# A fused attention and lookup-weight FFN kernel on eight cores: normed rows first, early down products, a norm as x * r + s, biases on semaphores of their own, and wo's load behind the query copies

## The chip, the cores and the metric

The kernel runs on the 8 cores of one Trainium2 chip. Each core takes 2 of the 16 batch rows and runs the same program; nothing is exchanged between cores. The metric is the device time in microseconds of the slowest core. Each core has TensorE (PE, matmuls into PSUM), VectorE (DVE), ScalarE (ACT), GpSimd (POOL) and SyncE (SP, which issues DMAs). Every engine works through its own instruction list in order, and engines wait for each other on semaphores.

## The reference

```python
x = x + tanh(g_xattn[0]) * xattn(layernorm(x), ctx, mask)      # x: 16 x 112 x 512, ctx: 16 x 375 x 512
x = x + tanh(g_ffn[0]) * ffn(layernorm(x))

def xattn(hs, at, mask):                                       # 16 heads of 32
    q, k, v = hs @ Wq.T + bq, at @ Wk.T + bk, at @ Wv.T + bv   # split into heads
    scores = where(mask > 0.5, clip(q @ k.T / sqrt(32), -50, 50), -1e4)
    probs = softmax(clip(scores, -50, 50)); probs = probs / (probs.sum(-1) + 1e-8)
    delta = clip(residual_scale, 0, 0.3) * ((probs @ v) @ Wo.T + bo)
    return (delta - mean(delta)) / sqrt(var(delta) + 1e-5) * ln_gamma + ln_beta

def ffn(x):                                                    # 512 -> 1376 -> 512
    gate, up = x @ lut[gate_idx].T, x @ lut[up_idx].T          # 16-entry lookup table
    return (silu(gate) * up) @ lut[down_idx].T
```

All arithmetic is in float32. The three FFN matrices arrive as 16-bit indices into a table of 16 floats and are expanded into float32 on the chip.

## The kernel before

**The expansion.** The indices of a core form one matrix of 128 rows and 16640 columns: eleven tiles j = 0 to 10, each with the columns of gate, up and down. It is cut into 18 chunks: 0 of 512 columns, 1 to 15 of 1024, 16 of 512, 17 of 256. A chunk takes three engines. ACT makes four folds (`fold`, L552) and three masks (`mask_out`, L559 and L562). POOL makes six leaves (`make`, L886): two from the indices and four from ACT's folds. DVE picks between leaves under the masks in three copies: two double ones of 2 x 1024 columns (`pick_both`, L732) and one single (`pick`, L745). After the third pick the chunk's columns are weights. A double pick needs the mask of its level and the leaf that POOL makes from a fold of ACT.

**The attention and the rest** are interleaved with that. PE's work is an order written out by hand, `ORDER`: hs0 and hs1 (transposes of the normed rows), q0 to q3 (query projections), k*bm* and v*bt* (keys and values), r (value bias spread over rows), s*bi* (scores), pv*bg* (probabilities times values), o*b* (output projection), xn*b* (transposes of the rows normed a second time), f*j* (gate and up of tile j for batch row 0 alone, for the first five tiles). `_plan` gives each unit one of four PSUM banks, the one used longest ago (scores take a pair); a unit waits until the previous user of its bank has been emptied.

ACT, DVE and POOL run the chunk loop and count slots: 7 in a chunk for ACT, 3 for DVE, 6 for POOL. `ACT_AT`, `DVE_AT` and `POOL_AT` say after which slot each other step is taken. A step taken there is waited for, and all that stands behind it on the engine waits too: "hs0": 4 puts the copy of hs0 behind ACT's third operation of chunk 0's round. The steps of DVE are stats and norm (row statistics and first norm), the clips of the scores, the evacuation of pv, values, ln*b*0 to ln*b*5 (residual norm), the early products f*j* and hid*j*. POOL's are root (variance to reciprocal deviation of the first norm), consts, affine, beta*b* and ln*b*0 to ln*b*5, of which the last (L911) writes the second norm, xn, as (x - mean) * rstd.

**After the units** PE runs `gate_up(0)`, then `gate_up(j)` and `down(j-1)` in turn, then `down(10)`. A `gate_up` waits until the chunks with its columns are picked (`expanded`); `down(j)` waits for hid*j* on DVE and adds into two banks, one for each batch row. For j < 5 `gate_up` has only batch row 1 to do, as f*j* did row 0, but `down(j)` does both rows. At the end DVE adds the residual (L861) and SP stores.

**SP's queue** before: lut, x, wq, bq, bk, wk, ctx0, wv, ctx1, then bv, mask, two gates and res on one semaphore, gamma, beta and bo on another, then wo, then a wait for q3's copy and eight copies of the queries into a block layout (`q_placed`), which the first scores need. POOL issues the index loads on a queue of its own.

Of the kernel before, what the change touches and what calls it, by code (L numbers as in the profile page):

```python
# [12 lines left out]
KT = H // P  # L13
# [47 lines left out]
LAST = []  # L61
DOUBLES = TT * NG // 2
EARLY = 5

ORDER = (
    "hs0 hs1 q0 q1 q2 q3 k00 k01 r k02 v00 v01 k03 v02 s00 k10 s01 k11 pv00 s02 k12 s03 pv01 k13 s04 v10 s05 v11 "
    "v12 s10 pv02 pv03 s11 o0 pv10 s12 s13 pv11 xn0 s14 s15 pv12 pv13 f0 o1 f1 f2 f3 f4 xn1").split()

ACT_AT = {"hs0": 4, "hs1": 4, "q0": 6, "q1": 9, "q2": 10, "q3": 11, "k00": 14, "k01": 15, "k02": 17, "k03": 27,
# [4 lines left out]
DVE_AT = {"stats": 1, "norm": 1, "r": 10, "v00": 11, "v01": 12, "v02": 14, "clip00": 14, "clip01": 16,  # L74
# [6 lines left out]
POOL_AT = {"root": 3, "consts": 18, "affine": 30, "beta0": 30, "beta1": 33, "ln00": 58, "ln01": 58, "ln02": 58,  # L81
    "ln03": 60, "ln04": 60, "ln05": 60, "ln10": 67, "ln11": 67, "ln12": 67, "ln13": 69, "ln14": 69, "ln15": 69}


def _plan():
    last = [None] * BANKS
    age = [-1] * BANKS

    def unit(name):
        if name.startswith("s"):  # L90
            place = min(((0, 1), (2, 3)), key=lambda pair: max(age[bank] for bank in pair))
        else:
            place = (min(range(BANKS), key=lambda bank: age[bank]),)
        names = [n for n, _ in UNITS]
        BEFORE[name] = sorted({last[bank] for bank in place if last[bank]}, key=names.index)
        UNITS.append((name, place[0]))
        for bank in place:
            last[bank] = name
            age[bank] = len(UNITS)
        LAST[:] = last  # L100
    for name in ORDER:
        unit(name)
# [40 lines left out]
def flamingo_kernel(nc, ins, out):  # L143
# [10 lines left out]
    with top:  # L154
# [89 lines left out]
        w_loaded = {n: sem(f"{n}_loaded") for n in ("wq", "wk", "wv", "wo")}  # L244
        lut_loaded = sem("lut_loaded")
        consts_loaded = sem("consts_loaded")
        biases_loaded = sem("biases_loaded")
        rows_loaded = sem("rows_loaded")
        idx_loaded = [sem(f"idx_loaded{i}") for i in range(SLOTS)]
        q_placed = sem("q_placed")  # L250
# [29 lines left out]
        hid_done = sem("hid_done")  # L280
        down_mm = sem("down_mm")
        y_done = sem("y_done")
        CONSTS = 5
        LN, LN_POOL = 6, 6

        def first_of(j):

# [68 lines left out]
        with nc.Block() as block:  # L356

            @block.sync
            def _(sp):
                sp.dma_start(lut[:, 0:LUT], ins["lut"]).then_inc(lut_loaded, 16)  # L360
                sp.dma_start(x[:], ins["x"].rearrange("(b s) h -> s b h", b=B)).then_inc(x_loaded, 16)
                sp.dma_start(wq, ins["wq"]).then_inc(w_loaded["wq"], 16)
                sp.dma_start(bq[:], ins["bq"]).then_inc(biases_loaded, 16)
                sp.dma_start(bk[:], ins["bk"]).then_inc(biases_loaded, 16)
                sp.dma_start(wk, ins["wk"]).then_inc(w_loaded["wk"], 16)
                sp.dma_start(ctx[0], ins["ctx"][0]).then_inc(ctx_loaded[0], 16)
                sp.dma_start(wv, ins["wv"]).then_inc(w_loaded["wv"], 16)
                sp.dma_start(ctx[1], ins["ctx"][1]).then_inc(ctx_loaded[1], 16)
                for tile, name in ((bv[:], "bv"), (mask[:], "mask"), (gates[:, 0:1], "g_xattn"), (gates[:, 1:2], "g_ffn"),
                                   (res[:, 0:1], "res")):  # L370
                    sp.dma_start(tile, ins[name]).then_inc(consts_loaded, 16)  # L371
                for tile, name in ((gamma, "gamma"), (beta, "beta"), (bo, "bo")):
                    sp.dma_start(tile[:], ins[name]).then_inc(rows_loaded, 16)
                sp.dma_start(wo[:], ins["wo"]).then_inc(w_loaded["wo"], 16)

                emptied(sp, f"q{KT - 1}")
                sp.wait_ge(pool_set, MASKS + 3)
                for b in range(B):
                    for j in range(HG):
                        rows = slice(j * HD, (j + 1) * HD)  # L380
                        sp.dma_start(q_blk[rows, b, :, j % 2 * S:(j % 2 + 1) * S], q_t[rows, :, b, :]).then_inc(q_placed, 16)
                for b in range(B):
                    sp.wait_ge(y_done, b + 1)
                    sp.dma_start(out[b], y[b][:]).then_inc(y_stored, 16)
                sp.wait_ge(y_stored, 16 * B)

            @block.tensor
            def _(pe):
# [22 lines left out]
                def attention_unit(name):  # L411
# [10 lines left out]
                            pe.wait_ge(w_loaded["wv"], 16)  # L422
                        project(name, lambda k: ctx[b][:, k, t * TP:(t + 1) * TP], lambda k: wv[:, k, :], TP, H)
                    elif kind == "r":
                        pe.wait_ge(consts_loaded, 16 * CONSTS)
                        to = begin(name)
                        for k in range(KT):
                            mm = nc.tensor.matmul(to[0:TP, k * P:(k + 1) * P], bv[:, k:k + 1].broadcast_to([P, TP]), ident[:],
# [93 lines left out]
                def down(j):  # L522

                    at, w = TCOL[j] + 2 * KT * JW[j], JW[j]
                    expanded(pe, at + H)
                    pe.wait_ge(hid_done, j + 1)
                    if j == 0:
                        emptied(pe, f"f{EARLY - 1}")
                        for part in (2, 3):
                            emptied(pe, LAST[part])  # L530
                    for b in range(B):
                        left = early_hid[j] if b < first_of(j) else hid[j % 2][0:w, b * S:(b + 1) * S]
                        mm = nc.tensor.matmul(bank[2 + b][0:S, 0:H], left,  # L533
                                              weights[0:w, at:at + H], start=(j == 0), stop=(j == JT - 1))
                        mm.then_inc(down_mm, 1)

                for name, _ in UNITS:
                    attention_unit(name)
# [7 lines left out]
            def _(act):  # L546
# [18 lines left out]
                def copy_out(name):  # L565
# [299 lines left out]
            def _(pool):  # L865
# [22 lines left out]
                def ln(b, k):  # L888
# [155 lines left out]
```

## Time and profile before

| | |
|---|---|
| time, median of 3 runs | 182.37 us (182.2 to 182.38) |
| time of the profiled execution | 182.81 us |
| its span, first to last instruction, on the slowest core | 180.0 us (the cores: 179.1 to 180.0) |
| mean granted clock of TensorE | 0.959 to 0.972 of full speed |
| busy: ACT, PE, DVE, POOL | 147.6, 146.0, 143.7, 140.6 us |

The profile is of one execution on the slowest core, with times from the start of its span. The median is 0.44 us below the profiled execution's own time. A row of the timeline gives the start, the time to the end of the last instruction in it, the engine, the line, the operation, what it writes and reads, the count, and in brackets how long the engine stood idle before it and what ended that wait. Instructions of one engine overlap slightly, so a step between starts is a little shorter than a duration.

### The profile page before, as it was taken

Reading aid. Unit: us, or ns where it says so; the run is one execution under the profiler, and the core shown is the slowest. Engines: PE = TensorE matmul, PEld = TensorE weight load, DVE = VectorE, ACT = ScalarE, POOL = GpSimd, SP = SyncE. Lnnn points to the kernel's source line nnn. Section 1 sums busy time; section 2 is a strip of 40 time slices with the busy share of each in tenths; the row PEclk is TensorE's granted clock in tenths of the full one; section 3 lists DMA queues with packets and bytes.
Section 4 is the critical chain, followed back from the end, with each engine's and each line's share of the span. In section 5 each row is a group of like instructions: output and inputs, shape, how many; then the busy total and the mean of one; then the engine's idle time right before and its main releaser. Section 6 shows DMA issues by size and latency. Waiting matters only on the chain.

```text
span 180.0 us, 2687 instructions; the slowest of 8 cores (179.1 to 180.0 us)
## 1 busy us (share of the span) xinstructions
PE 146.0 (81%) x968; PEld 99.2 (55%) x968; DVE 143.7 (80%) x147; ACT 147.6 (82%) x186; POOL 140.6 (78%) x152
## 2 busy tenths in 40 slices
PE   0030999999997999897975679993899999999991
PEld 0030895545454664446444555692877677777750
DVE  4755555679967899999999879998576978979942
ACT  3257699899999999999966498983779999999920
POOL 6499587799999968868887339489696999899810
PEclk9999999999999999999999789999589999999999
DMA  4999995991015001500150000033000410100003
GB/s 98 233 177 291 265 276 184 302 126 30 4 16 102 0 4 10 106 0 4 11 109 0 0 4 0 4 38 78 0 0 0 66 26 0 16 0 0 0 0 102
DMA packets 5392, 12.07 MB, mean 67 GB/s; under 512 B 2627, under 2 KB 2883, under 8 KB 4868
## 3 DMA queue, kind: packets, MB, share of 16 engines
q0 software_dynamic: 1440, 4.26, 15.5%
q1 hardware_dynamic: 3940, 7.65, 14.1%
q8 instruction: 7, 0.11, 0.2%
q14 instruction: 5, 0.04, 0.1%
HBM read 15.25 MB, written 0.46 MB: 87 GB/s over the span
## 4 chain that ended last, share of the span: by engine, by line
ACT 31%; PE 28%; DVE 10%; DMA 9%; SPq 8%; issue 6%; POOL 6%; DVEq 0%; POOLq 0%; ACTq 0%
ACT ring L552 14%; PE bank_pair L517 14%; DMA res<-in_res 9%; PE bank_pair L533 8%; ACT mask_ps L559 7%; DVE expanded_to L732 6%; SPq L371 5%; ACT bank_pair L586 4%; ACT mask_ps L562 3%; PE bank_pair L399 3%; POOL delta L911 2%; PE bank_pair L454 2%; POOL expanded_to L886 1%; DVE prob L667 1%; DVE inv_den L752 1%
## 5 line engine op out<-in xcount | busy, mean ns | idle before, releaser
L886 POOL TENSOR_SCALAR ring<-ring,slope,height 128x1024 f32<-128x1024 f32 (+2 forms) x72 | 79.9, 1115 | 22.7 <-ACT ring L552 22.3
L732 DVE COPY_PREDICATED expanded_to<-mask_ps,ring 128x2048 f32<-128x2048 int32 (+2 forms) x36 | 81.5, 2265 | 18.5 <-POOL ring L886 11.4
L552 ACT ACTIVATE ring<-idx,corner 128x1024 f32<-128x1024 uint16 (+2 forms) x72 | 75.2, 1064 | 8.3 <-DMA idx<-in_idx 8.3
L399 PE MATMUL bank_pair<-expanded_to 128*128 128x375 f32 (+1 forms) x112 | 42.7, 532 | 0.0
L886 POOL TENSOR_SCALAR expanded_to<-idx,pair_step,pair_base 128x1024 f32<-128x1024 uint16 (+2 forms) x36 | 39.6, 1106 | 3.0 <-DMA idx<-in_idx 2.6
L559 ACT ACTIVATE mask_ps<-idx,minus 128x1024 int32<-128x1024 uint16 (+2 forms) x36 | 37.2, 1033 | 0.3 <-DVE expanded_to L732 0.2
L517 PEld LDWEIGHTS bank_pair<-hs_t,expanded_to 128*128 128x128 f32 (+1 forms) x176 | 29.9, 210 | 6.7 <-issue 5.5
L517 PE MATMUL bank_pair<-hs_t,expanded_to 128*128 128x112 f32 (+2 forms) x176 | 31.8, 340 | 1.3 <-ACT hs_t L596 0.8
L399 PEld LDWEIGHTS bank_pair<-expanded_to 128*128 128x128 f32 (+1 forms) x112 | 20.6, 189 | 18.5 <-issue 11.7
L745 DVE COPY_PREDICATED expanded_to<-mask_ps,expanded_to 128x1024 f32<-128x1024 int32 (+2 forms) x18 | 21.9, 1214 | 1.8 <-ACT mask_ps L562 1.2
L562 ACT ACTIVATE mask_ps<-idx,minus 128x1024 int32<-128x1024 uint16 (+2 forms) x18 | 18.6, 1033 | 2.5 <-DVE expanded_to L732 2.2
L533 PE MATMUL bank_pair<-expanded_to,q_t 128*112 128x512 f32 (+1 forms) x34 | 16.2, 592 | 0.0
L667 DVE TENSOR_SCALAR prob<-bank_pair 125x896 f32<-125x896 f32 x12 | 13.1, 1089 | 3.4 <-ACT bank_pair L586 3.3
L586 ACT ACTIVATE bank_pair<-bank_pair,mask_bias 125x448 f32<-125x448 f32 x24 | 13.5, 606 | 0.7 <-PE bank_pair L454 0.7
L399 PE MATMUL bank_pair<-hs_t,expanded_to 128*128 128x224 f32 x32 | 8.7, 445 | 4.9 <-ACT hs_t L596 4.9
L405 PE MATMUL bank_pair<-ident,hs 112*128 112x112 f32 x8 | 1.8, 401 | 11.6 <-DVE hs L739 11.6
L399 PEld LDWEIGHTS bank_pair<-hs_t,expanded_to 128*128 128x128 f32 x32 | 7.9, 251 | 5.6 <-issue 5.2
L496 PEld LDWEIGHTS bank_pair<-hs_t,expanded_to 128*128 128x128 f32 x80 | 9.2, 192 | 0.7 <-issue 0.7
L533 PEld LDWEIGHTS bank_pair<-expanded_to,q_t 128*112 128x112 f32 (+1 forms) x34 | 6.0, 177 | 6.1 <-issue 6.1
L496 PE MATMUL bank_pair<-hs_t,expanded_to 128*128 128x112 f32 x80 | 9.3, 276 | 0.0
L454 PE MATMUL bank_pair<-q_blk,expanded_to 64*125 64x224 f32 x48 | 7.2, 433 | 2.2 <-DVEq L800 2.2
L405 PEld LDWEIGHTS bank_pair<-ident,hs 112*128 112x128 f32 x8 | 1.4, 223 | 11.6 <-DVE hs L739 11.6
(88 smaller groups left out, 133.2 us busy)
## 6 DMA issues: line engine op xcount, KB each, us to landing
idx<-in_idx POOLq DMA_DIRECT2D x7, 512.0 KB, 5.2
expanded_to<-in_ctx SPq DMA_DIRECT2D x2, 750.0 KB, 21.9
expanded_to<-in_wq SPq DMA_DIRECT2D x1, 1024.0 KB, 10.9
expanded_to<-in_wk SPq DMA_DIRECT2D x1, 1024.0 KB, 15.1
expanded_to<-in_wv SPq DMA_DIRECT2D x1, 1024.0 KB, 22.3
wo<-in_wo SPq DMA_DIRECT2D x1, 1024.0 KB, 11.5
x<-in_x SPq DMA_DIRECT2D x1, 448.0 KB, 5.0
q_blk<-q_t SPq DMA_DIRECT2D x8, 56.0 KB, 5.4
```

Source lines behind the costliest of these rows:

```text
L399: mm = nc.tensor.matmul(to[0:rows, 0:cols], left(k), right(k), start=(k == 0), stop=(k == KT - 1))
L496: mm = nc.tensor.matmul(to[:, part * S:(part + 1) * S], weights[:, at:at + P], xf_t[:, k, 0, :], start=(k == 0), stop=(k == KT - 1))
L517: mm = nc.tensor.matmul(bank[part][0:w, first * S:ROWS], weights[:, at:at + w], xf_t[:, k, first:B, :].rearrange("p b s -> p (b s)"), star ...
L533: mm = nc.tensor.matmul(bank[2 + b][0:S, 0:H], left, weights[0:w, at:at + H], start=(j == 0), stop=(j == JT - 1))
L552: nc.scalar.activation(leaf_to(n, leaf), chunk_idx(n), ACT.Abs, bias=corner[:, COLUMN[leaf]:COLUMN[leaf] + 1]).then_inc(fold_done, 1)
L559: nc.scalar.activation(to, chunk_idx(n), ACT.Abs, scale=SPREAD[level], bias=minus[:, level:level + 1]).then_inc(mask_set, 1)
L562: nc.scalar.activation(to, chunk_idx(n), ACT.Relu, bias=minus[:, level:level + 1])\
L586: nc.scalar.activation(scores_of(name, c), scores_of(name, c), ACT.Exp, scale=SCORE_SCALE, bias=mask_bias[:, t, b:b + 1]).then_inc(exp_don ...
L667: nc.vector.tensor_scalar(prob[:, own, :].rearrange("p t (a c) -> p t a c", a=2), bank_pair[bank_of(name) // 2][0:TP, :, 0:GC].rearrange(" ...
L732: nc.vector.copy_predicated(both_halves(n), choice.unsqueeze(1).broadcast_to([P, 2, width(n)]), both_leaves(n, ("low_mid", "low_out")[leve ...
L745: nc.vector.copy_predicated(to, choice, other).then_inc(picked, 1)
L886: nc.gpsimd.tensor_scalar(leaf_to(n, leaf), from_, times, plus, ALU.mult, ALU.add).then_inc(leaf_done, 1)
```

## The change

It is one change in several parts.

- **Rows first.** POOL's root moves from slot 3 to slot 1, ahead of chunk 0's leaves; ACT's copies of hs0 and hs1 move from slot 4 to slot 1.
- **Semaphores.** bq, bk and bv get one each. r waits for bv alone, not for res; bk is issued behind ctx0, bv ahead of wv; consts are now 4 loads.
- **Order and slots.** `ORDER` and the three tables are rewritten: k02 goes behind v00, most attention steps come earlier against the expansion (s00 on ACT from slot 30 to 28, clip00 on DVE from 14 to 13, ahead of chunk 4's first pick), xn0 later on ACT (61 to 64), ln03 to ln06 on POOL at 58 to 60 as before, xn1 from 75 to 76, silu0 from 76 to 79.
- **Early down products.** Units d0 to d4 add `down(j)` of batch row 0 for the first five tiles into bank 2: d0 and d1 ahead of xn1, d2 to d4 behind it. `down(j)` then does only row 1 for j < 5.
- **Second norm.** A new small step computes s = -mean * r, and xn is x * r + s.
- **wo.** Its load is issued behind the eight query copies.

```diff
 ORDER = (
-    "hs0 hs1 q0 q1 q2 q3 k00 k01 r k02 v00 v01 k03 v02 s00 k10 s01 k11 pv00 s02 k12 s03 pv01 k13 s04 v10 s05 v11 "
-    "v12 s10 pv02 pv03 s11 o0 pv10 s12 s13 pv11 xn0 s14 s15 pv12 pv13 f0 o1 f1 f2 f3 f4 xn1").split()
+    "hs0 hs1 q0 q1 q2 q3 k00 k01 r v00 k02 k03 v01 v02 s00 k10 s01 k11 s02 pv00 k12 s03 pv01 k13 s04 v10 s05 "
+    "pv02 v11 v12 pv03 s10 s11 o0 pv10 s12 s13 pv11 s14 s15 pv12 xn0 pv13 f0 o1 f1 f2 f3 f4 d0 d1 xn1 d2 d3 d4").split()
...
-        CONSTS = 5
-        LN, LN_POOL = 6, 6
+        CONSTS = 4
+        LN, LN_POOL = 6, 7
...
-                sp.dma_start(bq[:], ins["bq"]).then_inc(biases_loaded, 16)
-                sp.dma_start(bk[:], ins["bk"]).then_inc(biases_loaded, 16)
+                sp.dma_start(bq[:], ins["bq"]).then_inc(bq_loaded, 16)
                 sp.dma_start(wk, ins["wk"]).then_inc(w_loaded["wk"], 16)
                 sp.dma_start(ctx[0], ins["ctx"][0]).then_inc(ctx_loaded[0], 16)
+                sp.dma_start(bk[:], ins["bk"]).then_inc(bk_loaded, 16)
+                sp.dma_start(bv[:], ins["bv"]).then_inc(bv_loaded, 16)
...
-                sp.dma_start(wo[:], ins["wo"]).then_inc(w_loaded["wo"], 16)
 
                 emptied(sp, f"q{KT - 1}")
...
                         sp.dma_start(q_blk[rows, b, :, j % 2 * S:(j % 2 + 1) * S], q_t[rows, :, b, :]).then_inc(q_placed, 16)
+                sp.dma_start(wo[:], ins["wo"]).then_inc(w_loaded["wo"], 16)
...
                     elif kind == "r":
-                        pe.wait_ge(consts_loaded, 16 * CONSTS)
+                        pe.wait_ge(bv_loaded, 16)
...
+                    elif kind == "d":
+                        j, = args
+                        at = TCOL[j] + 2 * KT * JW[j]
+                        expanded(pe, at + H)
+                        emptied(pe, f"f{j}")
+                        if j == 0:
+                            begin(name)
+                        nc.tensor.matmul(bank[DOWN][0:S, 0:H], early_hid[j], weights[:, at:at + H], start=(j == 0),
+                                         stop=False).then_inc(unit_mm, 1)
...
-                    for b in range(B):
+                    for b in range(1 if j < DOWNS else 0, B):
...
+                    elif k == 5:
+                        pool.wait_ge(ln_pool, before + 5)
+                        nc.gpsimd.tensor_scalar(rs[:, 5:6], mv_b[:, b, 1, 0:1], rs[:, 4:5], -1.0, ALU.mult, ALU.mult)\
+                            .then_inc(ln_pool, 1)
                     else:
-                        pool.wait_ge(ln_pool, before + 5)
-                        nc.gpsimd.tensor_scalar(xn[b][:], x1[b][:], mv_b[:, b, 1, 0:1], rs[:, 4:5], ALU.subtract, ALU.mult)\
+                        pool.wait_ge(ln_pool, before + 6)
+                        nc.gpsimd.tensor_scalar(xn[b][:], x1[b][:], rs[:, 4:5], rs[:, 5:6], ALU.mult, ALU.add)\
                             .then_inc(ln_pool, 1)
```

## Rows read from the trace of the kernel before

**Rows 1.** The page: busy time of the engines.

```profile
PE 146.0 (81%) x968; PEld 99.2 (55%) x968; DVE 143.7 (80%) x147; ACT 147.6 (82%) x186; POOL 140.6 (78%) x152
```

**Rows 2.** Timeline of PE, from xn1's transposes to the end.

```profile
125.05 0.67 PE L405 MATMUL bank_pair<-ident,delta 112*128 112x112 f32 x4 [2.75 <-POOL delta L911]
126.56 6.52 PE L517 MATMUL bank_pair<-hs_t,expanded_to 128*128 128x112 f32 x32 [0.84 <-ACT hs_t L596]
...
143.08 1.12 PE L517 MATMUL bank_pair<-hs_t,expanded_to 128*128 128x112 f32 x8 [0.42 <-DVE q_t L814]
...
169.56 3.19 PE L517 MATMUL bank_pair<-hs_t,expanded_to 128*96 128x224 f32 x16
172.58 3.60 PE L533 MATMUL bank_pair<-expanded_to,q_t 128*112 128x512 f32 x8
```

**Rows 3.** Timeline of DVE: the third pick of chunk 16.

```profile
170.14 0.74 DVE L745 COPY_PREDICATED expanded_to<-mask_ps,expanded_to 128x512 f32<-128x512 int32 x1
```

**Rows 4.** Timeline of ACT, first part.

```profile
14.44 1.15 ACT L552 ACTIVATE ring<-idx,corner 128x1024 f32<-128x1024 uint16 x1 [2.91 <-DMA idx<-in_idx]
...
17.14 0.95 ACT L596 ACTIVATE hs_t<-bank_pair 128x448 f32<-128x448 f32 x2
...
21.60 0.45 ACT L578 ACTIVATE q_t<-bank_pair,bq 128x224 f32<-128x224 f32 x1 [1.46 <-PE bank_pair L399]
...
50.56 1.09 ACT L586 ACTIVATE bank_pair<-bank_pair,mask_bias 125x448 f32<-125x448 f32 x2
```

**Rows 5.** Timeline of PE: queries, first keys, first scores.

```profile
18.24 8.66 PE L399 MATMUL bank_pair<-hs_t,expanded_to 128*128 128x224 f32 x32 [4.86 <-ACT hs_t L596]
26.73 5.22 PE L399 MATMUL bank_pair<-expanded_to 128*128 128x375 f32 x16
32.32 1.14 PE L428 MATMUL bank_pair<-ident,bv 128*125 128x128 f32 x8 [0.37 <-DMA res<-in_res]
...
48.74 1.02 PE L454 MATMUL bank_pair<-q_blk,k_t 64*125 64x224 f32 x8
```

**Rows 6.** Line L366, the load of ctx0.

```profile
L366 SPq DMA_DIRECT2D expanded_to<-in_ctx x1: 940/940/940, 3.9 to 3.9; - x1
...
DMA to landing us min/median/max: 19.4/19.4/19.4
```

**Rows 7.** Timeline of DVE: clip00, later waits, the pick behind clip15.

```profile
51.69 1.09 DVE L667 TENSOR_SCALAR prob<-bank_pair 125x896 f32<-125x896 f32 x1 [1.61 <-ACT bank_pair L586]
...
58.94 2.49 DVE L732 COPY_PREDICATED expanded_to<-mask_ps,ring 128x2048 f32<-128x2048 int32 x1 [1.36 <-POOL ring L886]
...
104.08 1.09 DVE L667 TENSOR_SCALAR prob<-bank_pair 125x896 f32<-125x896 f32 x1 [1.28 <-ACT bank_pair L586]
...
106.58 2.55 DVE L732 COPY_PREDICATED expanded_to<-mask_ps,ring 128x2048 f32<-128x2048 int32 x1
```

**Rows 8.** The page: the query copies, KB of each, us to landing.

```profile
q_blk<-q_t SPq DMA_DIRECT2D x8, 56.0 KB, 5.4
```

**Rows 9.** Timeline of ACT around xn1: its waits for PE.

```profile
125.76 0.55 ACT L596 ACTIVATE hs_t<-bank_pair 128x448 f32<-128x448 f32 x1 [2.90 <-PE bank_pair L405]
...
128.61 0.26 ACT L608 ACTIVATE q_t<-bank_pair 128x112 f32<-128x112 f32 x1 [1.30 <-PE bank_pair L517]
...
132.03 0.26 ACT L608 ACTIVATE q_t<-bank_pair 128x112 f32<-128x112 f32 x1 [1.10 <-PE bank_pair L517]
```

**Rows 10.** Timeline of POOL: gamma's scaling, a small norm step, second norm.

```profile
47.98 0.68 POOL L933 TENSOR_SCALAR gamma<-gamma,tanh_g 128x512 f32<-128x512 f32 x1
...
121.98 0.19 POOL L907 TENSOR_SCALAR rs_b<-mv_b 112x1 f32<-112x1 f32 x1
...
122.91 2.08 POOL L911 TENSOR_SCALAR delta<-hs,mv_b,rs_b 112x512 f32<-112x512 f32 x1
```

**Rows 11.** Stretches: busy time of engines, then PEclk (granted), DMA share, GB/s.

```profile
94.00:96.00 2.00, 0.44 (x4) 0.47 (x6) 1.82 (x5) 2.00 (x4) 1.20 (x2) 1.00 0.00 0
...
126.00:128.00 2.00, 1.44 (x7) 1.47 (x8) 0.55 (x1) 1.31 (x2) 2.00 (x3) 0.50 0.00 0
```

More of the change, by code:

```diff
@@ L63 @@
 EARLY = 5
+DOWN = 2
+DOWNS = 5
 ORDER = (
-    "hs0 hs1 q0 q1 q2 q3 k00 k01 r k02 v00 v01 k03 v02 s00 k10 s01 k11 pv00 s02 k12 s03 pv01 k13 s04 v10 s05 v11 "
-    "v12 s10 pv02 pv03 s11 o0 pv10 s12 s13 pv11 xn0 s14 s15 pv12 pv13 f0 o1 f1 f2 f3 f4 xn1").split()
-ACT_AT = {"hs0": 4, "hs1": 4, "q0": 6, "q1": 9, "q2": 10, "q3": 11, "k00": 14, "k01": 15, "k02": 17, "k03": 27,
[4 rows of a table removed]
-DVE_AT = {"stats": 1, "norm": 1, "r": 10, "v00": 11, "v01": 12, "v02": 14, "clip00": 14, "clip01": 16,
[6 rows of a table removed]
-POOL_AT = {"root": 3, "consts": 18, "affine": 30, "beta0": 30, "beta1": 33, "ln00": 58, "ln01": 58, "ln02": 58,
-    "ln03": 60, "ln04": 60, "ln05": 60, "ln10": 67, "ln11": 67, "ln12": 67, "ln13": 69, "ln14": 69, "ln15": 69}
+    "hs0 hs1 q0 q1 q2 q3 k00 k01 r v00 k02 k03 v01 v02 s00 k10 s01 k11 s02 pv00 k12 s03 pv01 k13 s04 v10 s05 "
+    "pv02 v11 v12 pv03 s10 s11 o0 pv10 s12 s13 pv11 s14 s15 pv12 xn0 pv13 f0 o1 f1 f2 f3 f4 d0 d1 xn1 d2 d3 d4").split()
+ACT_AT = {"hs0": 1, "hs1": 1, "q0": 6, "q1": 7, "q2": 9, "q3": 10, "k00": 14, "k01": 14, "k02": 19, "k03": 22,
[4 rows of a table added]
+DVE_AT = {"stats": 1, "norm": 1, "r": 8, "v00": 9, "v01": 13, "v02": 13, "clip00": 13, "clip01": 14,
[6 rows of a table added]
+POOL_AT = {"root": 1, "consts": 24, "affine": 26, "beta0": 28, "beta1": 28, "ln00": 55, "ln01": 55, "ln02": 55,
+    "ln03": 58, "ln04": 58, "ln05": 60, "ln06": 60, "ln10": 67, "ln11": 67, "ln12": 67, "ln13": 69, "ln14": 69,
+    "ln15": 69, "ln16": 69}
 def _plan():
@@ L87, in _plan @@
     age = [-1] * BANKS
+    free = list(range(BANKS))
     def unit(name):
-        if name.startswith("s"):
+        if name == "d0":
+            free.remove(DOWN)
+        if name.startswith("d"):
+            place = (DOWN,)
+        elif name.startswith("s"):
             place = min(((0, 1), (2, 3)), key=lambda pair: max(age[bank] for bank in pair))
         else:
-            place = (min(range(BANKS), key=lambda bank: age[bank]),)
+            place = (min(free, key=lambda bank: age[bank]),)
         names = [n for n, _ in UNITS]
@@ L246, in flamingo_kernel @@
         consts_loaded = sem("consts_loaded")
-        biases_loaded = sem("biases_loaded")
+        bq_loaded = sem("bq_loaded")
+        bk_loaded = sem("bk_loaded")
+        bv_loaded = sem("bv_loaded")
         rows_loaded = sem("rows_loaded")
@@ L362, in _ @@
                 sp.dma_start(wq, ins["wq"]).then_inc(w_loaded["wq"], 16)
-                sp.dma_start(bq[:], ins["bq"]).then_inc(biases_loaded, 16)
-                sp.dma_start(bk[:], ins["bk"]).then_inc(biases_loaded, 16)
+                sp.dma_start(bq[:], ins["bq"]).then_inc(bq_loaded, 16)
                 sp.dma_start(wk, ins["wk"]).then_inc(w_loaded["wk"], 16)
                 sp.dma_start(ctx[0], ins["ctx"][0]).then_inc(ctx_loaded[0], 16)
+                sp.dma_start(bk[:], ins["bk"]).then_inc(bk_loaded, 16)
+                sp.dma_start(bv[:], ins["bv"]).then_inc(bv_loaded, 16)
                 sp.dma_start(wv, ins["wv"]).then_inc(w_loaded["wv"], 16)
                 sp.dma_start(ctx[1], ins["ctx"][1]).then_inc(ctx_loaded[1], 16)
-                for tile, name in ((bv[:], "bv"), (mask[:], "mask"), (gates[:, 0:1], "g_xattn"), (gates[:, 1:2], "g_ffn"),
+                for tile, name in ((mask[:], "mask"), (gates[:, 0:1], "g_xattn"), (gates[:, 1:2], "g_ffn"),
                                    (res[:, 0:1], "res")):
@@ L528, in down @@
                         emptied(pe, f"f{EARLY - 1}")
-                        for part in (2, 3):
-                            emptied(pe, LAST[part])
-                    for b in range(B):
+                        emptied(pe, LAST[DOWN + 1])
+                    for b in range(1 if j < DOWNS else 0, B):
                         left = early_hid[j] if b < first_of(j) else hid[j % 2][0:w, b * S:(b + 1) * S]
@@ L534, in down @@
                                               weights[0:w, at:at + H], start=(j == 0), stop=(j == JT - 1))
-                        mm.then_inc(down_mm, 1)
+                        mm.then_inc(down_mm, B if j < DOWNS else 1)
                 for name, _ in UNITS:
@@ L571, in copy_out @@
                         b, m = args
+                        if b == 0 and m == 0:
+                            act.wait_ge(bk_loaded, 16)
                         nc.scalar.activation(k_t[b][:, m, :], from_[:, 0:T], ACT.Identity, bias=bk[:, m:m + 1])\
@@ L576, in copy_out @@
                         if m == 0:
-                            act.wait_ge(biases_loaded, 16 * 2)
+                            act.wait_ge(bq_loaded, 16)
                         nc.scalar.activation(q_t[:, m, :, :].rearrange("p b s -> p (b s)"), from_[:, 0:ROWS], ACT.Identity,
```

20 rows, old and new, of tables (ACT_AT, DVE_AT) are left out of this document.

## The prediction, as it was made

> **What bounds the kernel now.** I read the page first, then the timelines from the end backwards, then the waits at the start.
>
> The page says that no engine alone is the bound: four are busy for 140.6 to 147.6 us of 180 [rows 1]. So the end is what to look at. From 143.08 on PE has no idle time left; gate_up(10) starts at 169.56, its 16 matmuls issue over 3.02 us, and down(9) and down(10) follow until 176.18 [rows 2]. That looks like a TensorE bound. But the second half of gate_up(10), up, starts at 169.56 + 1.51 = 171.07, and it needs chunk 16, whose third pick ends at 170.14 + 0.74 = 170.88 [rows 3]. PE's queue and the expansion thus meet 0.2 us apart. **Relieving one of them alone buys at most 0.2 us; both have to move.** I follow the expansion first, then PE.
>
> **Part 1: rows first.** ACT copies hs0 and hs1 at 17.14 (0.95 us) and waits 1.46 us for q0 before 21.60; ahead of both it stood idle for 2.91 us until its index load came at 14.44 [rows 4]. Today PE is done with the transposes 4.86 us before it starts q0 at 18.24, at 13.4 [rows 5]; with root first I expect that at about 12, so the copies fit into the idle time. That is their cover: past 14.44 - 0.95 = 13.5, each us late costs ACT one. q0 to q3 then start near 13 instead of 18.24, need at most today's 8.66 us [rows 5], and q0's wait goes. ACT gains 0.95 + 1.46 = 2.4 us. POOL's leaves of chunk 0 start some 0.3 us later (an estimate), as root now waits for the statistics; the mask of ACT that needs chunk 0's picks stands behind two folds, and without that cover it would cost those 0.3.
>
> **Part 2: keys to first scores.** PE works from k00 at 26.73 to the first scores at 48.74 with one gap, r's wait of 0.37 us for res [rows 5]: 21.6 us of work. The order of k, v and r changes, not their number. With the queries done by 22, k00 waits only for ctx0, which lands at 3.9 + 19.4 = 23.3 [rows 6]. Scores start at 23.4 + 21.6 = 45.0 and are done at 46.0, 3.7 us earlier. On ACT the exponentials started at 50.56 [rows 4]; two slots earlier at about 1.04 us each, and 2.4 us from part 1, is 46.1. Both meet, so clip00 ends near 48.4 instead of 51.69 + 1.0 = 52.7 [rows 7]. Chunk 4's first pick (2.4 us) was done ahead of clip00 and now stands behind it, and with it the whole expansion, for some 3 us in which DVE has nothing to do: net gain 4.3 - 2.4 = 1.9 us.
>
> The eight query copies are issued by about 33 without wo ahead of them and take about 5.4 us to land [rows 8]; the first scores need them at 45, which leaves some 6 us of cover, and each us past it is one lost. wo lands later than now, but only o0 reads it, behind all scores of batch row 0. bk behind ctx0 is covered by k00's 2.6 us of matmuls [rows 5]. consts, which needs res, is taken later by POOL and holds it no longer. All these I cost at nothing.
>
> **Part 3: the middle.** From 52.7 to 106.58 DVE is nearly never idle: 1.36 us for POOL at 58.94 and 1.28 for ACT at 104.08 are the waits [rows 7]. Work is the same 53.9 us. As the attention steps stand earlier against the expansion, I expect both waits to go and about 0.6 us of small new ones: DVE reaches this point 1.9 + 2.0 = **3.9 us** earlier.
>
> **Part 4: second norm and xn1.** The old form of xn took 2.08 us for 512 columns; gamma's multiply and add over the same 512 took 0.68, and a step on one column 0.19 [rows 10]. The new form is therefore 0.68 + 0.19 + 0.1 between them = 0.97, 1.1 us less for each row. Bounds: 0.68 below, and 2.08 + 0.29 if the new form is no faster. At xn1 three waits of ACT for PE stand in a row, 2.90 + 1.30 + 1.10 = 5.3 us [rows 9]. Now one more mask (1.04 us) stands ahead of xn1, xn1 comes 1.1 us sooner against it, and silu0 stands three slots later. I expect ACT to find all three ready, to wait 0.9 us for a pick instead, and to lose 0.5 less in smaller waits: gain 5.3 - 0.9 + 0.5 = **4.9 us**.
>
> The Trainium skill speaks against this part: GPSIMD Engine Reference, section 3.1, says that an elementwise loop of one or two operations is bound by the port at 1.03 cycles per element, so subtract-multiply and multiply-add should cost the same, an estimate of 0.44 us for 512 columns. The trace disagrees, with 2.08 against 0.68 us for 512 [rows 10]; by that page alone the rewrite would only add its small step.
>
> From here ACT's list to the end has no waits that matter in either kernel, so chunk 16 is ready 3.9 + 4.9 = **8.8 us** earlier, at 162.1.
>
> **Part 5: PE's end.** A down of one row is two matmuls, 3.60 / 8 x 2 = 0.86 issued [rows 2]; five of them, 4.3 us, leave the last stretch. They stand next to xn1, d0 and d1 in time that PE spent idle (2.75 us [rows 2]), d2 to d4 while ACT copies xn1. Then the clock: after that gap PE is granted half speed [rows 11], which is 1.2 of 2.4 GHz, and its first 32 matmuls take 0.20 us each [rows 2], as much as 224-column ones at 169.56, so half is lost: 3.2 us. With f4, d0 and d1 directly ahead of xn1 I expect no gap and full speed. Last, PE starts on gate_up(0) about 4 us earlier, as xn1 moves with part 3. 4.3 + 3.2 + 4 = 11.5, less about 1 for products of DVE that come late: PE alone would end 10.5 us earlier. The expansion's 8.8 decides.
>
> **The sum.** After chunk 16 at 162.1 come 1.5 us of up(10) and two downs, 4 x 0.86 = 3.44: PE ends at 167.1 instead of 176.2, **9.1 us** earlier; what follows it is unchanged. 182.81 - 9.1 = 173.7 for the profiled execution, and 0.44 less, 173.3, against the median. What a measurement here can tell from no change is about 0.2%, 0.4 us.
>
> **Rivals.**
>
> *A, the forecast:* 171.5 to 175.0 as its own range. Chance 0.60.
>
> *B, the first keys are late.* PE is idle from 21 or 22 to 23.4 ahead of k00. After the gap of 4.86 us q0 took until ACT's copy at 21.60, 3.3 of the 8.66 us of four such units [rows 4, 5]; after xn1's 2.75 us half speed was granted; with only 0.44 us of work in the two from 94, full speed [rows 2, 11]. The new gap lies among these. At half speed for one such spell k00 and k01 (5.2 us) lose 3; then ACT waits for k01, the scores are done at 49, and all of part 2 is gone and a little more: 173.3 + 3 = 176.3. Chance 0.18. The Trainium skill (TensorE: Matmul & The Clock Gate, section "What's actually happening") states that the idle state is the throttled one and activity lifts it; the trace agrees with 0.50 after the gap at 125 [rows 11].
>
> *C, the norm is no cheaper:* multiply-add with two operands per row takes the 2.08 us of the old form. Then xn1 comes 0.3 later instead of 1.1 earlier, 1.4 us of ACT's waits stay, and xn0 holds POOL as long: 175 to 175.5. Against it: 0.68 against 2.08 us [rows 10]. Chance 0.06. This is the case of the Trainium skill's rule in part 4 (GPSIMD Engine Reference, section 3.1).
>
> *D, PE decides at the end.* If PE still falls to half speed near xn1, 3.2 us of its 11.5 stay, and with 2 more for late products it ends 6.3 us earlier: 176.1. For it: eleven tiles are as much work as before. Against: d0 to d4 fill the gap. Chance 0.08.
>
> *E, slower.* clip00 stands ahead of chunk 4's picks, so the expansion stops until the first scores are through. They need the eight query copies, which now queue behind gamma, beta and bo; ctx0 took 19.4 us to land behind other loads [rows 6]. Each us by which the scores come after 46 costs one. The whole gain is lost when they come after 55, which asks of copies issued by 33 that they take 22 us, more than ctx0 took and four times what they take now [rows 8]. Price if they do: 183 to 187. Chance 0.05; 0.03 remains for cases between.
>
> **How the numbers follow.** 173.3 is A's. Fastest: if DVE's 0.6 and ACT's 0.9 us don't appear and PE's chain decides, 10.5 to 11 us, 171.5; with the norm at its lower bound 171. Slowest: B to D reach 176.3, B with D 178. Range 170.8 to 178.0. Faster by over 0.2%: A to D and most of the rest, 0.92; within 0.2% 0.02; slower 0.06.
>
> **What would show it.** ACT's copies of hs ahead of 14.4 and k00 at 23.4 (part 1, 2); the first clip ending near 48.4 after a wait of about 3 us for v02 and scores; L911's successor at 0.7 us; xn1's copy near 117 to 119 without a wait of ACT for PE; granted clock 1.00 at gate_up(0); PE waiting about 1 us for chunk 16 in front of up(10). I am wrong if DVE after clip00 has new waits of several us (order of the bank pairs), if half speed shows at 23 or near xn1, or if PE has no wait before up(10).

## The result, and the profile after

The changed kernel takes 177.26 us (median of 4 runs, 176.48 to 177.64); the kernel before takes 182.38 in the same comparison. The ratio is 0.9718, with a 95% interval of 0.9675 to 0.9761. The gain is 5.1 us where 9.1 were forecast. Ratios here and below leave disturbed runs out; the profiled executions of e4 and e7 are of that kind, and no total is taken from them.

The profiled execution took 176.48 us, with a span of 174.3 us on its slowest core, core 7, against 180.0 before. The page shows the same picture as [rows 1]: four engines are busy for 138 to 148 us, and none is the bound alone.

```profile
PE 146.7 (84%) x968; PEld 97.2 (56%) x968; DVE 144.8 (83%) x147; ACT 148.1 (85%) x186; POOL 138.4 (79%) x154
```

I read it in the order of the forecast. First ACT at the start, the answer to [rows 4]:

```profile
12.93 0.55 ACT L617 ACTIVATE hs_t<-bank_pair 128x448 f32<-128x448 f32 x1 [0.70 <-PE bank_pair L416]
13.85 0.55 ACT L617 ACTIVATE hs_t<-bank_pair 128x448 f32<-128x448 f32 x1 [0.38 <-PE bank_pair L416]
14.97 1.15 ACT L571 ACTIVATE ring<-idx,corner 128x1024 f32<-128x1024 uint16 x1 [0.58 <-DMA idx<-in_idx]
```

The two copies now stand ahead of the index load's landing, 0.58 us before it: their cover is nearly used up, but it holds. PE, the answer to [rows 5] and then to [rows 2]:

```profile
14.54 8.48 PE L410 MATMUL bank_pair<-hs_t,expanded_to 128*128 128x224 f32 x32 [0.73 <-ACT hs_t L617]
22.85 5.22 PE L410 MATMUL bank_pair<-expanded_to 128*128 128x375 f32 x16
27.91 1.03 PE L439 MATMUL bank_pair<-ident,bv 128*125 128x128 f32 x8
...
44.23 1.03 PE L465 MATMUL bank_pair<-q_blk,k_t 64*125 64x224 f32 x8
...
77.05 1.02 PE L465 MATMUL bank_pair<-q_blk,expanded_to 64*125 64x224 f32 x8
80.17 1.66 PE L465 MATMUL bank_pair<-q_blk,expanded_to 64*125 64x224 f32 x8 [2.10 <-DVE att_t L775]
81.77 2.04 PE L491 MATMUL bank_pair<-bo,ones 1*112 1x512 f32 x2
83.74 5.41 PE L496 MATMUL bank_pair<-wo,att_t 128*112 128x512 f32 x8
...
122.16 0.60 PE L416 MATMUL bank_pair<-ident,delta 112*128 112x112 f32 x4 [0.18 <-POOL delta L936]
122.60 2.74 PE L517 MATMUL bank_pair<-expanded_to,k_t 128*112 128x512 f32 x6
125.17 2.83 PE L537 MATMUL bank_pair<-hs_t,expanded_to 128*128 128x112 f32 x24
130.01 1.12 PE L537 MATMUL bank_pair<-hs_t,expanded_to 128*128 128x112 f32 x8 [2.00 <-DVE q_t L835]
...
165.30 1.75 PE L537 MATMUL bank_pair<-hs_t,expanded_to 128*96 128x224 f32 x8 [0.69 <-DVE expanded_to L766]
166.89 3.60 PE L552 MATMUL bank_pair<-expanded_to,q_t 128*112 128x512 f32 x8
```

The start and the end are as forecast: no gap between the queries and k00, no wait ahead of r, full pace at xn1, and a short wait for chunk 16 ahead of up(10). The middle is not. PE stands idle for 2.10 us ahead of s11, since s11 writes banks that DVE has not yet emptied, and then everything is slow: s11 takes 1.66 us where eight instructions of the same form take 1.02 at 77.05, bias and output projection (o0) 2.04 + 5.41. In the kernel before, s10 stood ahead of pv02 and pv03, and PE had no such gap there; s11 and o0 then:

```profile
85.35 1.02 PE L454 MATMUL bank_pair<-q_blk,expanded_to 64*125 64x224 f32 x8
...
87.41 3.66 PE L485 MATMUL bank_pair<-wo,att_t 128*112 128x512 f32 x8
```

DVE of the changed kernel, the answer to [rows 7] and [rows 3], shows what waits for it:

```profile
47.02 1.09 DVE L688 TENSOR_SCALAR prob<-bank_pair 125x896 f32<-125x896 f32 x1 [2.00 <-ACT bank_pair L607]
48.07 2.50 DVE L753 COPY_PREDICATED expanded_to<-mask_ps,ring 128x2048 f32<-128x2048 int32 x1
...
89.19 0.70 DVE L785 BATCH_NORM_STATS2 stats_b<-bank_pair 112x6 f32<-112x512 f32 x1 [3.62 <-PE bank_pair L496]
...
104.53 2.57 DVE L753 COPY_PREDICATED expanded_to<-mask_ps,ring 128x2048 f32<-128x2048 int32 x1
...
164.51 0.73 DVE L766 COPY_PREDICATED expanded_to<-mask_ps,expanded_to 128x512 f32<-128x512 int32 x1
```

The statistics of o0 wait 3.62 us. The old waits of 1.36 and 1.28 us did go, but this one takes their place. POOL's second norm, the answer to [rows 10]:

```profile
120.97 0.26 POOL L932 TENSOR_SCALAR rs_b<-mv_b,rs_b 112x1 f32<-112x1 f32 x1
121.33 0.77 POOL L936 TENSOR_SCALAR delta<-hs,rs_b 112x512 f32<-112x512 f32 x1
```

**One execution holds the comparison by itself.** Its cores run the same program, yet core 6 ended at 170.0 us and the other seven at 173.1 to 174.3. PE of core 6, in the same stretch:

```profile
79.12 1.02 PE L465 MATMUL bank_pair<-q_blk,expanded_to 64*125 64x224 f32 x8 [2.10 <-DVE att_t L775]
80.07 1.11 PE L491 MATMUL bank_pair<-bo,ones 1*112 1x512 f32 x2
81.11 3.69 PE L496 MATMUL bank_pair<-wo,att_t 128*112 128x512 f32 x8
```

The same 2.10 us of idle time, but the work behind it at full pace. The stretches say why (busy time of PE, PEld, DVE, ACT, POOL, then PEclk, DMA share, GB/s), first core 7, then core 6:

```profile
80.00:84.00 4.00, 3.83 (x11) 1.78 (x12) 4.00 (x4) 3.89 (x6) 2.59 (x3) 0.55 0.00 0
84.00:88.00 4.00, 4.00 (x6) 1.47 (x6) 1.57 (x2) 4.00 (x5) 2.39 (x2) 0.59 0.00 0
```

```profile
80.00:84.00 4.00, 4.00 (x11) 1.60 (x10) 4.00 (x3) 4.00 (x6) 2.64 (x3) 1.00 0.00 0
84.00:88.00 4.00, 3.04 (x58) 1.79 (x56) 3.59 (x7) 3.85 (x5) 2.54 (x6) 1.00 0.02 4
```

Core 7 was granted about half of full speed, 1.2 of 2.4 GHz, for most of these eight us; core 6 all of it. DVE of core 6 starts the statistics at 84.84 after a wait of 0.30 us instead of 3.62, which is 3.3 us; s11, bias and o0 together take 3.3 us less (1.02 + 1.11 + 3.69 against 1.66 + 2.04 + 5.41). The core ends 4.3 us earlier; the other 1.0 it had since its first clip, which came at 45.97 instead of 47.02. The time of a run is that of its slowest core, so one core that falls is enough; in each of the four runs at least four cores end at 173.6 us or later.

### The profile page after: what moved, and what is told of

Its sections match the earlier page's. It is cut to its first block, busy times and chain, and to the rows that moved or that the text cites. A ratio compares the mean times of both kernels' runs of the same rounds, so it can differ in the third digit from the quotient of the medians.

```text
span 174.3 us, 2697 instructions; the slowest of 8 cores (170.0 to 174.3 us)
## 1 busy us (share of the span) xinstructions
PE 146.7 (84%) x968; PEld 97.2 (56%) x968; DVE 144.8 (83%) x147; ACT 148.1 (85%) x186; POOL 138.4 (79%) x154
## 4 chain that ended last, share of the span: by engine, by line
PE 40%; ACT 23%; DVE 14%; issue 8%; POOL 7%; DMA 4%; SPq 0%; DVEq 0%; POOLq 0%
PE bank_pair L410 23%; ACT ring L571 11%; DVE expanded_to L753 7%; ACT mask_ps L578 6%; PE bank_pair L465 5%; DMA x<-in_x 4%; PE bank_pair L496 3%; POOL ring L907 3%; ACT mask_ps L581 3%; PE bank_pair L552 2%; PE bank_pair L537 2%; POOL expanded_to L907 2%; PE bank_pair L482 1%; DVE inv_den L773 1%; ACT bank_pair L607 1%
## 5 line engine op out<-in xcount | busy, mean ns | idle before, releaser
L537 PEld LDWEIGHTS bank_pair<-hs_t,expanded_to 128*128 128x128 f32 (+1 forms) x176 | 27.1, 188 | 9.0 <-issue 4.9
L537 PE MATMUL bank_pair<-hs_t,expanded_to 128*128 128x112 f32 (+2 forms) x176 | 29.5, 319 | 2.7 <-DVE q_t L835 2.0
L496 PE MATMUL bank_pair<-wo,att_t 128*112 128x512 f32 x16 | 9.5, 750 | 0.2 <-issue 0.2
L465 PEld LDWEIGHTS bank_pair<-q_blk,expanded_to 64*125 64x125 f32 x48 | 5.5, 229 | 7.5 <-issue 5.6
```

The lines of the kernel that those rows point to most:

```text
L465: mm = nc.tensor.matmul(scores_of(name, c)[:, half, :], k_t[b][rows, g, t * TP:(t + 1) * TP], q_blk[rows, b, g, :], start=True, stop=True, ...
L537: mm = nc.tensor.matmul(bank[part][0:w, first * S:ROWS], weights[:, at:at + w], xf_t[:, k, first:B, :].rearrange("p b s -> p (b s)"), star ...
```

## The experiments

The theory after this reading (theory 1): the idle time ahead of s11 lets the clock fall, and the slow work behind it costs 3 to 4 us. The rival (theory 2): o0 and s11 are late by the order of the work, whatever the clock. e1 to e4 ran beside the kernel before at 182.82 us, e5 to e8 at 183.04, e9 and e10 at 182.99; ratios are each to its own.

**e1 and e2: fill the idle time, or only shorten it.** Both empty v12 one slot earlier and write s11 in two halves, so that its first half need not wait for both banks. e1 also issues three spare matmuls of 224 columns ahead of s11, into a bank that s11 then overwrites.

```diff
-    "v11": 21, "v12": 23, ...
+    "v11": 21, "v12": 22, ...
...
+                        spans = [range(2)]
+                        if name == "s11":
+                            spans = [(0,), (1,)]
+                            emptied(pe, "v12")
+                            for n in range(FILL):
+                                nc.tensor.matmul(bank[2][0:TP, 0:2 * S], k_t[b][:, 0, 0:TP], q_blk[:, b, 0, :], start=True, stop=True)
...
```

FILL is 3 in e1 and 0 in e2.

> The changed kernel, with PE kept busy in its gap ahead of s11: v12 is evacuated one DVE slot earlier, so bank 2 is free while pv03 still stands in bank 3; PE then does three spare matmuls of 128 x 224 into bank 2, which the scores overwrite, s11's first half, and its second half once bank 3 is free. Theory 1 (TensorE's clock falls to half in that gap, which makes o0 3 us longer and holds DVE, ACT and POOL for it): granted clock 1.00 from 80 to 90 on nearly all cores, o0's eight matmuls at 3.7 us instead of 5.4, spans near 170 as core 6 has it in the changed kernel, 172.2 to 174.0 us. Theory 2 (o0 is late by the order of the steps, since DVE waits for it ahead of chunk 8's first pick, and the clock is a bystander): 177.0 to 177.6, as the changed kernel.

> As e1, but without the three spare matmuls: v12 a slot earlier and s11 in two halves, so the same steps in the same order, and a gap on PE of about 1.2 us left. Theory 1: the clock falls on most cores still, if this gap is enough; 175 to 177.5, and where it doesn't fall the span is near 170 as in e1. Theory 2: equal to e1 whatever e1 shows, since the order of steps is the same.

e1: 174.56 us, 0.9535 [0.9497, 0.9573]. e2: 176.98 us, 0.9679 [0.9638, 0.9719]. e1 is 3.3 us faster than the changed kernel (0.0183 of 182.4). Of these the better order alone brings 0.7, which the intervals do not tell from nothing; the rest, 2.6 us between e2 and e1 (0.0144), comes from work that computes nothing, issued into the gap. In the profiled execution of e2 PE waits only 1.33 to 1.37 us there, and yet the clock falls on all eight cores. PE of its core 0:

```profile
80.24 0.99 PE L479 MATMUL bank_pair<-q_blk,expanded_to 64*125 64x224 f32 x4 [1.36 <-DVE att_t L789]
...
83.08 6.15 PE L510 MATMUL bank_pair<-wo,att_t 128*112 128x512 f32 x8
```

In that of e1 seven of eight cores keep the clock through this stretch. Here are the stretches of core 3, whose o0 takes 3.69 us:

```profile
80.00:84.00 4.00, 4.00 (x13) 1.79 (x12) 4.00 (x4) 4.00 (x6) 2.64 (x4) 1.00 0.00 0
84.00:88.00 4.00, 4.00 (x61) 2.25 (x59) 3.66 (x6) 3.95 (x4) 2.94 (x4) 1.00 0.01 4
```

Core 0, the slowest at 172.6 us, fell all the same, though its PE shows no idle time there, and its o0 took 5.38 us:

```profile
76.00:80.00 4.00, 4.00 (x59) 3.11 (x51) 3.97 (x5) 4.00 (x6) 3.51 (x3) 1.00 0.00 0
80.00:84.00 4.00, 4.00 (x10) 1.72 (x10) 4.00 (x3) 4.00 (x6) 2.64 (x4) 0.82 0.00 0
84.00:88.00 4.00, 4.00 (x38) 1.77 (x40) 2.03 (x3) 3.82 (x4) 2.15 (x2) 0.76 0.00 0
```

Theory 1 stands and theory 2 falls, with one limit: filling the gap makes the fall rarer, not impossible, and by that one core e1 missed the range expected of it (172.2 to 174.0). e1 is also the fastest version of all that ran, beside e3, e8 and e10, which the intervals do not tell from it.

**e3: fill the next gap too.** As e1, with five spare matmuls more (FILL_14) ahead of s14, where PE again stands idle (2.58 us on core 3 of e1) and the clock falls again.

```diff
+                            if name == "s14":
+                                for n in range(FILL_14):
+                                    nc.tensor.matmul(bank[3][0:TP, 0:2 * S], k_t[b][:, 0, 0:TP], q_blk[:, b, 0, :], start=True, stop=True)
```

> As e1, and five spare matmuls into bank 3 ahead of s14, where PE waits 2.6 us for clip13 and its clock is at half from about 97 to 104. Theory 1: a further 0.5 to 1 us, since o1 comes sooner and DVE waited 0.9 us for it on core 6: 171.5 to 173.3. Theory 2: no change against e1, or 0.3 us more.

174.61 us, 0.9548 [0.952, 0.9576]: the same as e1; the further 0.5 to 1 us did not come. In the profiled execution five of eight cores keep the clock behind s14, and their DVE waits at most 0.18 us for the second output projection (o1), where four cores of e1 wait 0.94 to 1.64. But core 5, the slowest at 172.8 us, fell at 82 to 86 already, as core 0 of e1 did. So e3 does not show what this second gap is worth; the fall ahead of it still sets the time.

**e4: the changed kernel without the early down products.** d0 to d4 are gone, and `down(j)` does both rows for every tile.

```diff
-DOWNS = 5
+DOWNS = 0
-    "... f4 d0 d1 xn1 d2 d3 d4").split()
+    "... f4 xn1").split()
...
```

> The changed kernel without the early down products (all downs in the last stretch, as before). If PE's queue and the expansion meet within 0.7 us at the end, as the wait of 0.69 us ahead of the second half of gate_up(10) says, five products of 0.86 us more on PE, less that wait, add 3 to 3.6 us: 180.0 to 181.0. If the expansion alone sets the end: 177.0 to 177.8.

0.9945 [0.9901, 0.9989]: without these units four fifths of the gain are gone, 4.1 us (0.0227 of 182.4), a little more than expected. In the profiled execution the clock falls to 0.50 behind xn1 on all eight cores, where the changed kernel keeps 1.00 from 122 to 138 on all eight. PE of core 7, gate_up(0), up(1) and the last products:

```profile
124.09 5.30 PE L537 MATMUL bank_pair<-hs_t,expanded_to 128*128 128x112 f32 x24 [0.68 <-ACT hs_t L618]
130.19 1.11 PE L537 MATMUL bank_pair<-hs_t,expanded_to 128*128 128x112 f32 x8 [0.79 <-DVE q_t L836]
...
170.35 3.60 PE L553 MATMUL bank_pair<-expanded_to,q_t 128*112 128x512 f32 x8
```

up(1) starts at 130.19 where the changed kernel has 130.01, since PE waits less ahead of it; so on this core the fall costs at most 0.2 us. From there on PE has no idle time, and its last products start at 170.35 instead of 166.89: these 3.5 us are about what five products of 0.86 come to, less the old wait of 0.69 us. Cores 1 and 5 fall behind up(1) instead, and on core 5 the last products start only at 173.16; what that adds to the time of a run was not separated.

**e5: the old second norm, on top of e1.** The small step of the new norm stays, unused.

```diff
-nc.gpsimd.tensor_scalar(xn[b][:], x1[b][:], rs[:, 4:5], rs[:, 5:6], ALU.mult, ALU.add)...
+nc.gpsimd.tensor_scalar(xn[b][:], x1[b][:], mv_b[:, b, 1, 0:1], rs[:, 4:5], ALU.subtract, ALU.mult)...
```

> e1 with the second norm's large step in its old form, subtract and multiply; the small step stays, unused. The price given to it in the prediction: 1.3 us more for each row (0.77 to 2.08), and at xn1 all of it on the path, as ACT, PE and DVE meet there within 1 us: 1.0 to 1.9 us above e1's 174.6, 175.6 to 176.5. If xn1 has slack by now (ACT waits for a pick there): 174.4 to 174.8.

177.72 us, 0.9719 [0.9693, 0.9745]: 3.4 us above e1 (0.0184 of 183), more than expected. POOL takes 2.08 us for it instead of 0.77, and xn1's transposes on core 3 start at 120.17 instead of 119.27, which explains 0.9. Most of the rest shows behind gate_up(0). PE of core 2:

```profile
124.85 2.83 PE L551 MATMUL bank_pair<-hs_t,expanded_to 128*128 128x112 f32 x24
129.62 2.02 PE L551 MATMUL bank_pair<-hs_t,expanded_to 128*128 128x112 f32 x8 [1.95 <-DVE q_t L849]
131.43 1.79 PE L566 MATMUL bank_pair<-expanded_to,q_t 128*112 128x512 f32 x2
```

Its eight instructions of up(1) take 2.02 us where the changed kernel takes 1.12 at 130.01 after a wait as long. On six of eight cores the clock falls here, on cores 5 and 6 it does not, and these end at 172.3 and 172.1, the others at 174.0 to 176.5 (on cores 0 and 2 it also fell at 82 to 86). The seven cores of e1 that kept the clock ahead of o0 ended at 170.5 to 171.4, so the length of the norm is worth about 1.2 us and the fall 1.8 and more. The stretches of core 2, then of core 5:

```profile
128.00:130.00 2.00, 0.38 (x2) 0.41 (x3) 2.00 (x3) 2.00 (x3) 2.00 (x3) 0.89 0.00 0
130.00:132.00 2.00, 2.00 (x9) 1.75 (x9) 1.07 (x3) 2.00 (x3) 2.00 (x3) 0.50 0.00 0
```

```profile
128.00:130.00 2.00, 2.00 (x13) 1.51 (x14) 1.76 (x3) 2.00 (x3) 2.00 (x3) 1.00 0.00 0
130.00:132.00 2.00, 2.00 (x17) 1.75 (x17) 2.00 (x2) 1.70 (x4) 2.00 (x3) 1.00 0.00 0
```

**e9 and e10: spare matmuls ahead of up(1).** e9 is e5 with two spare matmuls of 512 columns there (FILL_UP is 2), into the bank that down(0) then overwrites; e10 is e1 with the same two.

```diff
+                        if j == 1 and part == 1:
+                            emptied(pe, f"f{EARLY - 1}")
+                            emptied(pe, LAST[DOWN + 1])
+                            for n in range(FILL_UP):
+                                nc.tensor.matmul(bank[DOWN + 1][0:S, 0:H], xf_t[:, 0, 0, :], weights[:, TCOL[0]:TCOL[0] + H], start=True, stop=True)
```

> This is e5 (spare matmuls ahead of s11, and the old norm, subtract then multiply) with two more spare matmuls of 512 columns ahead of up(1), in the 1.96 us that PE waits there for hid0; their output is overwritten by down(0). e5 came to 0.9719, about 3.1 us above e1, of which the longer norm explains 1 to 1.4: in its trace xn1's transposes come 0.9 us later than in e1, and on six of eight cores the granted clock then falls to 0.5 to 0.6 for 3 to 4 us behind that 1.96 us wait, on two cores (172.1 and 172.3 us) it does not. Theory: the clock is the other 1.7 us, so spares there bring it to 175.5 to 176.3 (0.960 to 0.964), with 1.00 at 128 to 133 on most cores. Rival: the 3 us are POOL's or ACT's own lateness through the long norm, and spares change nothing: 177.4 to 178.0 (0.971).

> This is e1 (new norm, spare matmuls ahead of s11) with the same two spare matmuls ahead of up(1). In e1 the clock holds through that wait (1.39 to 1.42 us there) on the cores looked at, so if the theory of e9 is right there is nothing to mend: the same as e1, 174.4 to 174.8 (0.953 to 0.955). If spares ahead of up(1) are worth something by themselves, it comes below 174.0; if they delay up(1), above 175.0.

e9: 176.12 us, 0.9617 [0.9541, 0.9693]; the median is 1.6 us below e5's, though the two intervals touch at 0.9693. The trace is plainer than the times: all eight cores hold 1.00 from 128 to 132. Core 2:

```profile
128.00:130.00 2.00, 1.83 (x11) 1.35 (x11) 1.74 (x4) 2.00 (x3) 2.00 (x3) 1.00 0.00 0
130.00:132.00 2.00, 2.00 (x18) 1.87 (x17) 1.98 (x1) 1.75 (x3) 2.00 (x2) 1.00 0.00 0
```

e10: 174.66 us, 0.9527 [0.9464, 0.9591], the same as e1, as there was no fall to mend. So the old norm costs by its length, and further by the clock that falls behind it. Why it falls there in e5 is not shown: in the changed kernel PE of cores 2 and 7 waits as long ahead of up(1), and no core falls.

**e6: the rows late again, on top of e1.**

```diff
-ACT_AT = {"hs0": 1, "hs1": 1, ...
+ACT_AT = {"hs0": 4, "hs1": 4, ...
...
-POOL_AT = {"root": 1, ...
+POOL_AT = {"root": 3, ...
```

> e1 with root and the copies of the rows at their old slots (POOL 3, ACT 4). If the chain queries, keys, first scores, clip00 carries the early gain: k00 starts near 26.7 instead of 22.9 and each us of it comes out at the end, 3.3 to 3.9 us more, 177.9 to 178.5. If only ACT's own 2.4 us count (copies and q0's wait): 176.6 to 177.2. If the middle absorbs it: 174.6.

177.96 us, 0.9718 [0.9679, 0.9757]: 3.3 us above e1 (0.0183 of 183). On core 0 k00 starts at 27.62, the first scores at 48.99, and clip00 ends at 52.3; in e1 these are 22.21, 43.58 and 47.9. From k00 to the scores it is 21.37 us in both: a fixed chain, moved as a block.

**e7: r waits for the constants again, on top of e1.**

```diff
                         pe.wait_ge(bv_loaded, 16)
+                        pe.wait_ge(consts_loaded, 16 * CONSTS)
```

> e1 with r waiting for mask, gates and res again, as well as for bv. If res lands near 32 as before the change, PE stands from 28 to 32 ahead of r, v00 and all behind come 4 us later, and so does clip00: 178 to 179. If res lands earlier now, because SP's queue stalls less, less: each us of wait costs one.

0.9748 [0.9724, 0.9772]: 3.9 us above e1 (0.0213 of 183). PE of core 0, then of core 4:

```profile
22.18 5.22 PE L412 MATMUL bank_pair<-expanded_to 128*128 128x375 f32 x16
29.83 1.11 PE L442 MATMUL bank_pair<-ident,bv 128*125 128x128 f32 x8 [2.44 <-issue]
```

```profile
23.60 5.22 PE L412 MATMUL bank_pair<-expanded_to 128*128 128x375 f32 x16
33.05 1.11 PE L442 MATMUL bank_pair<-ident,bv 128*125 128x128 f32 x8 [4.23 <-issue]
```

The added wait is the only change, and it holds r for 2.44 us on the one core and 4.23 on the other, until 29.83 and 33.05: the constants are there at another time on each core, and the slowest core sets the time.

**e8: wo's load ahead of the query copies, on top of e1.**

```diff
+                sp.dma_start(wo[:], ins["wo"]).then_inc(w_loaded["wo"], 16)
                 emptied(sp, f"q{KT - 1}")
...
-                sp.dma_start(wo[:], ins["wo"]).then_inc(w_loaded["wo"], 16)
```

> e1 with wo's load issued ahead of the eight query copies, as before. Costed at nothing in the prediction: the copies then land up to 3 us later, near 38, and the first scores need them at 44: 174.4 to 174.8. If the copies are near the path, they stall PE behind v02 and the time rises by as much.

0.9574 [0.9522, 0.9626], no difference from e1 that the intervals show. On core 3 the copies take 7.3 us to land instead of 4.2 in e1, and the cover holds.

## Why the prediction was right, and where it was wrong

The direction and the outer range held; of the 9.1 us, 5.1 came. The time lies above the forecast's own range of 171.5 to 175.0, and its cause stands in no rival at that place; that the outer range covers it is in part luck. By place, from the profiled execution: clip00 ends 4.6 us earlier (52.7 to 48.07), which less the 2.4 of the pick now behind it is 2.2; the point that [rows 7] shows at 106.58 comes at 104.53, 2.05 earlier, so the middle gave -0.15; chunk 16's third pick ends at 164.51 + 0.73 = 165.24 instead of 170.88, so the second norm and what follows gave 3.6. The sum is 5.6, the span's gain 5.7.

**Part 1 held.** The copies stand ahead of the index load, and q0's wait is gone.

**Part 2 held.** Forecast and measured: k00 23.4 and 22.85, first scores 45.0 and 44.23, end of clip00 48.4 and 48.07. That k00 fits is partly luck: the forecast had the queries done by 22 and k00 waiting for ctx0 until 23.3, but ctx0 landed at 3.7 + 16.5 = 20.2, and the queries, started at 14.54 instead of 13, set k00's start. Rival B put a fall of the clock into that gap; there is no gap to start one. One of its signs was none: q0's 3.3 us after the gap of 4.86 in the kernel before passed at a granted clock of 1.00 (18 to 22 us). And the forecast did not say what bv's own semaphore was worth: r's wait looks small in [rows 5], 0.37 us, but once k00 moves the semaphore carries part 2. Without it, e7 loses 3.9 us.

**Part 3 failed, and it is the step that made the forecast wrong.** It said that both waits go and about 0.6 us of small ones come, as attention stands earlier against the expansion. It looked at DVE and ACT and not at PE: in the new order s11 met banks that DVE had not emptied, the 2.10 us gap arose, and behind it seven cores fell to the half clock, which on core 7 stretched s11, bias and o0 by 3.3 us. The sign that the forecast named for being wrong, new waits of DVE of several us behind clip00 by the order of the bank pairs, came: 3.62 us. The term was forecast at +2.0 and measured at -0.15 on core 7. On core 6, by the same sums, it is +3.0 (its pick behind the last clip starts at 100.25), and chunk 16's third pick ends at 160.97, 1.1 us earlier than forecast. Rivals B and D had the mechanism, at k00 and at xn1; neither was its place. e1 against e2 shows the cause by removing it; what makes one core fall and another not stays open.

**Part 4 held in its mechanism and was mis-sized.** xn takes 0.77 us and its small step 0.26; against 0.97 for both with the pause between them it is 122.10 - 120.97 = 1.13. ACT's three waits at xn1 went, and the 0.9 us wait for a pick is there, 0.87 at 121.68. Of the 4.9 us, 3.6 reached DVE: its waits from there to chunk 16 fell from 8.1 to 4.6 us, and 1.31 and 1.11 us of them are still for POOL's ring, waits that the forecast did not name. Rival C, that the norm is no cheaper, was priced at 1.7 to 2.2 us; e5 puts the old norm, with the small step beside it, at 3.4, of which e9 returns 1.6 by its median, with the clock held. The Trainium skill (GPSIMD Engine Reference, section 3.1) has elementwise work with one or two operations bound by the port; the rows differ by operation, 2.08 against 0.77 us over the same 512 columns, and the measurement decides.

**Part 5 held.** The clock shows full pace behind xn1, gate_up(0)'s first 24 instructions in 2.83 us, where [rows 2] had 32 in 6.52; and PE waits 0.69 us ahead of up(10), where about 1 was forecast. The expansion decides the end; without the early products PE would, as e4 shows. The 3.2 us of half clock in PE's sum need not be a full gain, though: on core 7 of e4 such a fall costs at most 0.2, as PE then waits less ahead of up(1).

**Rival E**, slower through late query copies, had no sign: with e8 the copies take 3 us longer to land, and no loss shows.

## What to carry to other kernels

When a new order moves small matmuls ahead of a large one, look at TensorE's own gaps in front of work for which other engines wait: a 2.1 us gap cost 3.3 us behind it, and spare matmuls in the gap brought 2.6 us back. Compare the cores of one run with each other before building anything: a core with the same waits and another granted clock shows what the clock costs. And a wait of 0.4 us can be what holds the next one back: price it at the place to which the rest of the change moves it.

## What the runs showed of the hardware

The length of a gap alone does not decide whether the clock falls: after the same 2.10 us, core 6 kept 1.00 and core 7 was granted 0.55; after 1.95 to 1.96 us ahead of up(1) in e5, core 5 kept it and core 2 fell to 0.50. Behind the 1.33 to 1.37 us ahead of s11 in e2 all eight cores fell, and behind the 2.00 us ahead of up(1) in the changed kernel core 7 did not. The Trainium skill (TensorE: Matmul & The Clock Gate, section "What's actually happening") says that the window by which the activity is judged runs freely and is not tied to the kernel's start; cores that differ with equal waits agree with that, though no run here moves the window itself.

Core 0 of e1 fell to 0.82 and 0.76 in stretches in which its PE was busy 4.00 of 4.00 us. Why is open.
